# Turning the rounded weights of a decoder layer by transposing transfers instead of matrix transposes

### What is the reference?

```python
def _qlinear(qx, scale_x, scale, W, idx, out_idx=None):
    Wr = W[:, idx]
    w_scale = max(abs(Wr), axis=1, keepdims=True) / 448.0
    qw = fp8(Wr / w_scale)
    y = qx * scale_x @ (qw * w_scale).T * scale
    ...
g = _qlinear(qx, sx, sc, w_gate, up_idx, out_idx=down_idx)    # w_gate, w_up: 1408 x 512
u = _qlinear(qx, sx, sc, w_up, up_idx, out_idx=down_idx)
t = silu(g) * u
y = _qlinear(qt, st, sct, w_down, down_idx)                   # w_down: 512 x 1408
```

### Which lines change?

The transposes, the matmul that spreads the scales and ACT's copies of both go. SP issues three or four transposing transfers for each piece, from `qt` straight to `gate_w`, `up_w` or `down_w`, and the DVE waits for them before it writes that `qt` again. The 26 columns of row scales are kept in one tile, turned by one PE transpose behind the last step, copied by ACT, stored to a table in memory, and loaded again in the second block, spread over 112 partitions. SP's program in the first block gets `turn_piece(s)` at the end of each step and two more before `store_mean(B - 1)`.

```diff
+    def turn(self, sp, p, gate_w, up_w, down_w):
+        u, m, at, _ = self.pieces[p]
+        sp.wait_ge(self.quant, p + 1)
+        for h in range(self.tiles(p)):
+            ...
+            sp.dma_start(dst, self.qt[p % 2][:, h * P:(h + 1) * P], transpose=True).then_inc(self.turn_out[p % 2], 16)
+
+    def scales(self, pe, bank):
+        pe.wait_ge(self.inv_set, 2 * FC + DC)
+        return pe.transpose(bank[0:2 * FC + DC, 0:P], self.wsc[:, :, 0], self.ident[:])
...
             @block.sync
...
+                    turn_piece(s)
+                for p in (STEPS, STEPS + 1):
+                    turn_piece(p)
                 store_mean(B - 1)
                 for half in range(2):
                     sp.wait_ge(table_out[half], 8 * B)
                 sp.wait_ge(mean_stored, 16 * B)
+                sp.wait_ge(drain_act, drains_until(place["S", ()])[1])
+                sp.dma_start(scales[:], scale_rows[:]).then_inc(scales_out, 16)
+                for p in (STEPS, STEPS + 1):
+                    sp.wait_ge(pieces.turn_out[p % 2], pieces.turned(p))
...
             @block.tensor
-                    piece(s)
...
-                piece(STEPS)
+                pieces.scales(pe, bank("S")).then_inc(fill, 1)
...
-                piece(STEPS + 1)
...
             @block.scalar
-                    store_piece(s)
...
             @block.vector
                 def round_piece(p):
                     if p >= 2:
-                        dve.wait_ge(fill, filled("G", p - 2))
+                        dve.wait_ge(pieces.turn_out[p % 2], pieces.turned(p - 2))
                     pieces.round(dve, p)
...
             @block.sync
                 sp.dma_start(wqr[:], a["w_qr"]).then_inc(wqr_in, 16)
+                sp.wait_ge(scales_out, 16)
+                for s_, rows in ((gate_s, scales_gu[0]), (up_s, scales_gu[1]), (down_s, scales[2 * FC:2 * FC + DC])):
+                    sp.dma_start(s_[:].rearrange("t (u n) -> t u n", n=P), rows.unsqueeze(0).broadcast_to([T, *rows.shape])).then_inc(scales_in, 16)
```

More of the change, by code:

```diff
@@ L106, in __init__ @@
         self.amax = sb("amax", [P, 1])
-        self.wsc = [sb(f"wsc{k}", [P, 2]) for k in range(4)]
+        self.wsc = sb("wsc", [P, 2 * FC + DC, 2])
         self.inv = [sb(f"inv{k}", [P, 2]) for k in range(4)]
@@ L113, in __init__ @@
         self.quant = sem("quant")
+        self.turn_out = [sem(f"turn_out{k}") for k in range(2)]
     def first(self, u):
@@ L145, in inverse @@
         src = self.raw[u % 2][:, at:at + width] if u < FC else self.raw[u % 2][:]
-        wsc, inv = self.wsc[self.slot(p)], self.inv[self.slot(p)]
+        wsc, inv = self.wsc[:, self.inverses(p) - 1, :], self.inv[self.slot(p)]
         self.chain(dve.tensor_reduce(self.amax[:], src, AX.X, ALU.max, apply_absolute_value=True))
-        self.chain(dve.tensor_scalar(wsc[:], self.per_max[:], self.amax[:], None, ALU.mult))
-        dve.reciprocal(inv[:], wsc[:]).then_inc(self.inv_set, 1)
+        self.chain(dve.tensor_scalar(wsc, self.per_max[:], self.amax[:], None, ALU.mult))
+        dve.reciprocal(inv[:], wsc).then_inc(self.inv_set, 1)
     def scale(self, act, p):
@@ L166, in round, with tiles, turned @@
         magic_sub(dve, self.qt[p % 2][:, 0:width], y, bits).then_inc(self.quant, 1)
[L168 to L178, removed]
+    def tiles(self, p):
+        return self.pieces[p][3] // P
+    def turned(self, p):
+        return 16 * sum(self.tiles(q) for q in range(p % 2, p + 1, 2))
+    def turn(self, sp, p, gate_w, up_w, down_w):
+        u, m, at, _ = self.pieces[p]
+        sp.wait_ge(self.quant, p + 1)
+        for h in range(self.tiles(p)):
+            if u < FC:
+                dst = (gate_w if m == 0 else up_w)[:, h, u * P:(u + 1) * P]
+            else:
+                dst = down_w[:, at // P + h, (u - FC) * P:(u - FC + 1) * P]
+            sp.dma_start(dst, self.qt[p % 2][:, h * P:(h + 1) * P], transpose=True).then_inc(self.turn_out[p % 2], 16)
+    def scales(self, pe, bank):
+        pe.wait_ge(self.inv_set, 2 * FC + DC)
+        return pe.transpose(bank[0:2 * FC + DC, 0:P], self.wsc[:, :, 0], self.ident[:])
 def build(nc, a, out):
     table = nc.dram_tensor("key_table", [B * TROWS, KW], F32)
+    scales = nc.dram_tensor("scales", [2 * FC + DC, P], F32)
+    scales_gu = scales[0:2 * FC].rearrange("(u m) n -> m u n", m=2)
     table_rows = table[:].rearrange("(b r) n -> b r n", b=B)
@@ L230, in build @@
         rows_rot = sem("rows_rot")
+        scales_out = sem("scales_out")
+        scales_in = sem("scales_in")
         pool_chain = sem("pool_chain")
@@ L331, in build @@
             row_c = sb("row_c", [P, 2])
+            scale_rows = sb("scale_rows", [2 * FC + DC, P])
             w_out = sb("w_out", [P, DC, D])
@@ L448, in build @@
                     put("K", at, "A")
-                put("G", (s,), "A")
                 for k in joined_at(s):
@@ L456, in build @@
                     put("J", (B - 2,), "D")
-            put("G", (STEPS,), "A")
+            put("S", (), "A")
             put("O", (13,), "A")
@@ L460, in build @@
             put("J", (B - 1,), "D")
-            put("G", (STEPS + 1,), "A")
             put("O", (15,), "A")
@@ L519, in load_context, with turn_piece @@
                     sp.dma_start(ctx_t[b % 2], a["ctx_t"][b]).then_inc(ctx_in[b % 2], 16)
+                def turn_piece(p):
+                    pieces.turn(sp, p, gate_w, up_w, down_w)
                 for s in range(STEPS):
@@ L695, in sum_keys @@
                     return mm
-                def piece(p):
-                    pieces.transpose(pe, p, bank("G", p)).then_inc(fill, 1)
                 def join_queries(k):
@@ L833, in store_heads @@
                     act.activation(o_t[b % 4][:, j, :], o_ps[:, 0:T], ACT.Copy).then_inc(o_out, 1)
[L835 to L849, removed]
                 def store_joined(k):
@@ L893, in _ @@
                             store_product(h)
-                store_piece(STEPS)
+                act.activation(scale_rows[:], drain("S")[0:2 * FC + DC, 0:P], ACT.Copy).then_inc(drain_act, 1)
                 store_att(STEPS - 1)
@@ L901, in _ @@
                 norm_deviation(act, 0, 1)
-                store_piece(STEPS + 1)
                 store_product(15)
@@ L1483, in gate_up_products @@
                     at, width = FCH[n]
+                    if f == 0 and n == 0:
+                        dve.wait_ge(scales_in, 3 * 16)
                     for m, (dst, s) in enumerate(((hid, gate_s), (up, up_s))):
```

### What does the profiler show before the change?

One profiled execution on the slowest core, in us unless ns is written; L12 is line 12 of the kernel. 1 busy time (PEld: TensorE's weight loads), 2 busy tenths in 40 slices (PEclk: granted clock), 3 DMA queues, 4 the chain that ended last, 5 costly groups with the idle time before them and its releaser, 6 DMA issues.

```text
span 714.3 us, 11925 instructions
## 1 busy us (share of the span) xinstructions
PE 644.7 (90%) x4672; PEld 469.9 (66%) x4672; DVE 519.8 (73%) x835; ACT 360.8 (51%) x830; POOL 188.7 (26%) x179
## 2 busy tenths in 40 slices
PE   5899999999999997758999899999999999996853
PEld 5588866886787664327876858678585876844321
DVE  1686798988988787553637388796978969777574
ACT  1577775676567657532341528246172542634333
POOL 2122121231021002208043452444534245020110
PEclk9999999999999999888999999999999999998985
DMA  8952361241131422102010100102010020000000
GB/s 298 420 200 88 94 171 30 79 127 30 41 118 48 187 100 72 32 5 85 1 45 1 46 0 13 34 1 58 1 36 23 1 58 1 14 1 14 0 13 26
DMA packets 17144, 46.66 MB, mean 65 GB/s; under 512 B 3349, under 2 KB 8258, under 8 KB 15554
## 3 DMA queue, kind: packets, MB, share of 16 engines
q1 hardware_dynamic: 11650, 30.96, 12.7%
q0 software_dynamic: 5440, 14.95, 7.1%
HBM read 41.76 MB, written 4.15 MB: 64 GB/s over the span
## 4 chain that ended last, share of the span: by engine, by line
PE 37%; DVE 8%; ACT 6%; POOL 2%; issue 2%; DVEq 0%; POOLq 0%
PE ring L1221 13%; PE ring L1152 6%; PE ring L1239 4%; PE s_ps L1188 3%; PE ring L1158 3%; PE s_ps L1183 2%; PE ring L1140 2%; POOL rows_kv L238 1%; ACT k_r L1336 1%; PE ring L1255 1%; ACT hq_t L1396 1%; PE ring L1211 1%; DVE w_in L84 1%; DVE hq L89 1%; ACT q_n L1317 1%
## 5 line engine op out<-in xcount | busy, mean ns | idle before, releaser
L1221 PE MATMUL ring<-w_in,oc_t 128*112 128x512 f32 x256 | 111.3, 592 | 0.0
L617 PE MATMUL proj_ps<-x_t,w_in 128*128 128x224 f32 x512 | 104.9, 359 | 6.7 <-DMA w_in<-in_w_qk 6.7
L238 POOL DMA_INDIRECT rows_kv<-key_table,row_idx x64 | 64.2, 1003 | 171.0 <-PE ring L1211 93.9
L617 PEld LDWEIGHTS proj_ps<-x_t,w_in 128*128 128x128 f32 x512 | 96.2, 194 | 7.6 <-issue 7.2
L1221 PEld LDWEIGHTS ring<-w_in,oc_t 128*112 128x112 f32 x256 | 45.1, 177 | 61.0 <-issue 60.5
L819 ACT ACTIVATE prob<-score_ps,smax 112x112 f32<-112x112 f32 x256 | 66.0, 369 | 36.9 <-DVE smax L911 36.9
L911 DVE TENSOR_REDUCE smax<-score_ps 112x8 f32<-112x896 f32 x32 | 34.8, 1088 | 39.4 <-PE score_ps L638 39.3
L1095 POOL TENSOR_TENSOR w_in<-w_in,up 112x1024 f32<-112x1024 f32 (+1 forms) x14 | 29.0, 2092 | 104.6 <-ACT w_in L1371 104.6
L1375 ACT ACTIVATE up<-w_in,hs 112x1408 f32<-112x1408 f32 x7 | 10.3, 1469 | 69.6 <-DVE hs L1503 69.6
L1468 DVE SCALAR_TENSOR_TENSOR xprob<-outside,s_ps 112x1024 f32<-112x1024 bf16 x8 | 9.8, 1221 | 45.7 <-PE s_ps L1188 45.7
L134 POOL DMA_INDIRECT raw<-in_w_gate,order x11 | 15.3, 1392 | 101.1 <-ACT summ L158 95.7
(11 more groups left out here) (177 smaller groups left out, 1392.3 us busy)
## 6 DMA issues: line engine op xcount, KB each, us to landing
rows_kv<-in_ctx_t SPq DMA_DIRECT2D x8, 750.0 KB, 5.1
w_in<-in_w_o SPq DMA_DIRECT2D x4, 1024.0 KB, 4.9
w_in<-in_w_qk SPq DMA_DIRECT2D x3, 1024.0 KB, 14.9
raw<-in_w_down POOLq DMA_DIRECT2D x4, 704.0 KB, 5.7
key_table<-key_rows SPq DMA_DIRECT2D x8, 281.2 KB
x_t<-in_x_t SPq DMA_DIRECT2D x4, 448.0 KB, 6.2
x_all<-in_x SPq DMA_DIRECT2D x1, 1792.0 KB, 12.2
out<-x_all SPq DMA_DIRECT2D x8, 224.0 KB, 2.3
```

Source lines behind the costliest of these rows:

```text
L238: pool.indirect_dma_start(rows_kv[half][:, t, :], None, table[:], bass.IndirectOffsetOnAxis(row_idx[:, b * NT + t:b * NT + t + 1], 0))\
L617: mm = pe.matmul(r[:, i * 2 * T:(i + 1) * 2 * T], wqk[:, j, 2 * e + i, c, :], x_t[pair % 2][:, c, :], start=(c == 0), stop=(c == DC - 1))
L1221: mm = pe.matmul(r[0:T, :], oc_t[:, h].rearrange("p g q -> p (g q)"), wvo[:, h, :], start=(h == 0), stop=(h == NH - 1))
```

### How long did it take before?

| what | value |
|---|---|
| time, median of 3 runs | 721.29 us (721.09 to 724.13) |
| profiled execution: its own time, its span | 716.08 us, 714.3 us |
| granted clock of TensorE, mean | 0.964 |
| busy of the span: PE, DVE, ACT, POOL | 644.7, 519.8, 360.8, 188.7 us |
| window 30 to 120 us: PE, DVE, ACT | 89.21, 71.90, 63.27 of 90 us |
| window 120 to 210 us: PE, DVE, ACT | 89.20, 77.33, 59.10 of 90 us |
| window 210 to 290 us: PE, DVE, ACT | 71.40, 63.82, 53.27 of 80 us |
| last load of the opening list (`wdq`): issued, time to landing | 24.17 us, 19.5 us |
| first gather of the second block on POOL | 320.79 us |
| last key rotation on POOL that the PE waits for, ends | 336.5 us |

### What did the forecast say?

The prediction took the PE to bound the first block up to about 210 us, less tightly behind that. Gain, opening, end and transfers summed as 721.3 - 17 + 5 + 12 + 5 = 726 us, 8 in 10 between 713 and 750.

### Faster or slower?

Run time went up by 3.0%.

| | before | changed |
|---|---|---|
| time, median | 721.19 us (4 runs, 713.97 to 724.13) | 739.34 us (4 runs, 739.09 to 739.44) |
| ratio | | 1.0305, 95% interval 1.0252 to 1.0358 |
| profiled execution: its own time, its span | 716.08, 714.3 us | 739.30, 737.5 us |
| last rounding of a piece begins | 316.24 us | 318.43 us |
| second block: POOL's first gather begins | 320.79 us | 338.70 us |

The kernel became 18.1 us slower by the medians (739.34 less 721.19). The ratio is taken from the fast runs alone; the ratio of the two medians is 1.025. In the profiles the first gather of the second block on POOL came 17.9 us later (338.70 less 320.79), so the loss lies, nearly all of it, in the first block and its end. The spans differ by more, 23.2 us.

A forecast was written before the change was run, and what follows sets the result against it.

The forecast's parts named there:

- The end of the first block: Last mean row's store falls behind the last rounding, so POOL's gathers (10.6 us) follow it before the barrier: 12 us lost.
- The opening: First block's start: piece 0's transposes queue behind SP's opening loads, and the third rounding waits for them: about 5 us lost.
- The allowance of 5 us for the transfers themselves: First block's steps: 4 transfers a step on SP, and rounding waits when they land over two steps late: 5 us.
- The gain: First block's PE: 0.6 us freed for 26 of 34 pieces, 0.4 for 8; about 19 us, of which 17 counted.
- The way to the other side: Transposes land quickly, unhindered by opening loads; only 12 us at the end against 19 of freed PE: 714 us; faster 0.24.

### Why the prediction had the direction right and the size too small

The prediction was 726 us, slower, and the kernel took 739.3: inside the range that was given, but +18 us instead of +5. The main cause of the loss is two new waits on SP's one transfer queue, of about equal size. The last mean row's store, moved behind the last rounding by the place of the new transfers in SP's program, cost 13.8 us; roundings that wait for a transpose two pieces back, while that transpose stands behind loads in the queue, cost 15.1 us in two places (10.0 behind the opening loads, 5.1 behind the load of `x`). With the store alone put back the kernel took 725.8 us, with four buffers instead of two for the rounded pieces alone 724.9, with both 710.3, against 719.5 of the kernel before in the same comparison. The ledger at the beginning of the second block, from the profiles: 15.2 us earlier for what the freed engines and the opening gave, 17.4 later for the waits of the first block and a stretch at half the clock (318.43 against 300.99, the last rounding with and without both edits), 13.8 later for the store and 1.9 for the last piece's transfers behind it; the sum is +17.9.

**The end of the first block, predicted at 12 us: mechanism right, size too small.** The prediction said that POOL's eight gathers would follow the last rounding, 10.6 us of gathers with 4.5 us for issue and landing. The path measured from the end of the rounding to the second block's first gather is 19.7 us against 4.0 before (the prediction took 3.2), so 15.7. The gathers took about what was expected (324.88 to 334.67). What was too small is the 4.5 us beside them, which measured 9.9: three transposes took 3.7 us on SP before the store could even be issued, then 2.2 passed until POOL started, and 4.0 from the last gather to the second block's first. The 3.7 us are the part that was left out; without them the path is 15.7 us, near the predicted 15, as the kernel before shows: one added wait, which held the same store until the last rounding, gave just that path (316.07 to 331.80 us) and cost 12.3 us (731.8 against 719.5) without any transposing transfer.

**The opening, predicted at 5 us: this is a term that was mis-sized.** The reasoning held: piece 0's transposes queued behind the opening loads and the third rounding waited 8.59 us for them. With this wait the step was 8.6 us longer than the same step with four buffers (15.73 against 7.14), and the next one 1.4 us, in which the PE, back from 7.3 us of idle time, ran at half the clock; so 10.0. The wait ended about where the prediction had it, at 44.39 us, 4.5 behind the 39.91 of before. But the prediction took 39.91 as the time from which the wait counts, and the rounding was ready earlier in the changed kernel (it waited from 35.80), so more of the queue's time showed: the wait also swallowed the 4 us that the first two steps had gained (the third began at 34.71 us instead of 38.90).

**The allowance of 5 us for the transfers themselves: right in sum, but from one place.** The prediction feared four transfers a step on SP and landings over two steps late. Four take 4.9 us of an 8 us step and land 2.4 us after issue (median), and that costs the steps nothing: with four buffers no rounding waits at all, at the same 132 transfers. The 5.1 us came from one place, the load of `x`, 1792 KB, that landed 12.2 us after its issue with a piece's transposes right behind it (step 9 to 10 took 12.33 us instead of 8.40, the next 10.65 instead of 9.49). Another 1.7 us, in step 20 to 21, are no transfer's: from 199 to 203 us the granted clock was 0.50 and then 0.64, and three groups of matmuls took 7.1 us instead of 5.3 at 1.00 with four buffers. With the store moved the same 1.7 us showed in step 12 to 13 instead, at 0.56 to 0.59. Why the clock fell in these steps is not shown.

**The gain, predicted at 17 us: 15.2, about right in sum, but by a wrong count.** The prediction counted 0.6 us for nearly every piece, from the busy PE of the windows. In 20 of 30 steps it was about so, 0.55 us each on average, 11.0 us in all. Ten steps kept their length; in the one read closely the DVE was idle for 0.71 of 9.42 us. A PE that is busy for 89 of 90 us is not the limit of every step in that window. The other 4 us came in the first step, from weights that landed earlier and a matmul at the full clock behind a shorter wait, which the prediction didn't have; so that the sum came near 17 is in part luck.

**The way to the other side, 714 us, if opening loads didn't hold the transposes:** with four buffers, where they don't, the kernel took 724.9 us. It missed because the end cost 15.7 us and not 12, and the freed time was 15 and not 19. That makes 7.5 of the 10.9 us. In the profiles the second block began only 1.4 us later than in the kernel before (322.14 against 320.79), and the rest of the 5.4 us between the medians (724.9 against 719.5) lies behind that point; about 1 us of it is the second block's opening at half the clock, the other 3 aren't explained.

On the queue, the Trainium skill ("DMA: Bandwidth & Descriptors", section "Queues, rings and completion order") says that on each DMA engine the descriptors of one queue are consumed in the order of its ring. The trace agrees: the load of `x`, issued at 93.50 us, landed 12.2 us later, and the four transposes issued behind it from 93.99 on landed 10.0 to 12.2 us after their issue, the first of them at 106.2, behind the load's 105.7; the median of all is 2.4 us.

### What carries over to other kernels?

When work moves from a compute engine to transfers, read the whole program of the queue that issues them: every transfer behind the new ones inherits their waits, and a small store that another engine's long work hangs on must stay ahead of them. Give a tile that is freed by a transfer enough buffers to outlast the loads ahead of it in the same queue; two were enough for transposes on the PE, and not behind loads that land after 12 to 20 us in steps of some 8; four were, and three were not tried. To price freed engine time, go step by step and look for the steps in which another engine has no idle time left.

### What did the runs show of the hardware that wasn't expected?

A transposing transfer of 128x128 bf16 from SBUF to SBUF held SP for 1.09 to 1.23 us where the queue was free, two to four times an ordinary one (some 0.3 to 0.6 us; the load of `x` took 0.45), and landed 2.4 us after issue (median). While the opening loads were still under way SP was held longer: 11.13 us for four transposes, and 2.1 to 2.5 us for each of the last three ordinary loads before them.

After idle times of 7.3, 9.7 and 23.5 us the PE came back at half of the full clock, that is at 1.2 of 2.4 GHz. Behind the wait of the third rounding it had been idle for 7.31 us, the granted clock was 0.50 from 46 to 54 us, and 16 matmuls took 5.32 us in the changed kernel,

```profile
50.58 0.99 PE L674 MATMUL att_ps<-ident,att 112*112 112x112 f32 x4 [7.31 <-DVE att L928]
51.37 5.32 PE L644 MATMUL proj_ps<-x_t,w_in 128*128 128x224 f32 x16
```

where the same 16 took 3.21 us with four buffers:

```profile
43.84 3.21 PE L646 MATMUL proj_ps<-x_t,w_in 128*128 128x224 f32 x16
```

At the barrier, after 23.49 us of idle time, the windows of the changed kernel show it in the third number from the end:

```profile
320.00:330.00 10.00, 0.00 (x0) 0.00 (x0) 0.00 (x0) 0.00 (x0) 3.90 (x5) 0.50 0.17 41
330.00:340.00 10.00, 1.27 (x5) 0.95 (x6) 1.76 (x4) 0.54 (x1) 4.75 (x6) 0.50 0.26 66
340.00:350.00 10.00, 9.46 (x53) 8.92 (x52) 2.54 (x5) 0.36 (x1) 8.08 (x9) 0.54 1.04 281
350.00:360.00 10.00, 9.19 (x115) 8.34 (x114) 2.75 (x8) 4.75 (x9) 8.11 (x9) 1.00 0.04 10
```

With the store moved forward the PE was idle for 9.7 us at the barrier and came back at 0.50 as well, so that run can't tell the cost. In the profiled execution of before the PE waited only 0.94 us there, 0.78 was granted in the first 10 us, and the PE then stood 1.40 us waiting for POOL's rotated rows, 15.8 us behind the first gather:

```profile
336.55 1.09 PE L1169 MATMUL ring<-ident,rows_kv 128*128 128x128 f32 x8 [1.40 <-POOL rows_kv L252]
```

In the changed kernel POOL's rows were ready as early, but the PE reached them 16.9 us behind the first gather, without a wait:

```profile
355.55 1.10 PE L1176 MATMUL ring<-ident,rows_kv 128*128 128x128 f32 x8
```

So in the opening half the clock took up the PE's slack and cost 1.1 us.
